# Quantised cross attention over 12808 keys: scores kept in a ring of nine groups, six key ranges resident, part of the loads issued before the stage, third key plane split by lane halves

## The chip, the cores and the metric

The kernel runs as one program on the 8 NeuronCores of a Trainium2 chip, each with its own data in its own memory; the cores do not exchange anything. Each core has a TensorE (matmuls into PSUM), a VectorE, a ScalarE, a GpSimd and a SyncE that issues most DMAs. The metric is the device time of the slowest core in microseconds (us).

## The reference

Two blocks of five sub-layers each, cut down here to the sub-layer that the change touches. `x` is 8 x 64 x 512, `ctx` is 8 x 1601 x 512, so all 512 queries attend to one list of 8 x 1601 = 12808 keys. Queries, keys and values are rounded to steps of 1/127 of a maximum before use, and the attention weights to 1/255.

```python
x = x + _L0_xattn_ref(_layernorm(x), ctx, ...)          # batch attention
x = x + _L0_attn_ref(_layernorm(x), ...)
x = x + _L0_ffn_ref(_layernorm(x), ...)                 # experts
# the sub-layer of the change
def _L1_xattn_ref(x, cond, Wq, bq, Wkv, bkv, Wp, bp):
    B, N, C = x.shape
    H, hd = 16, 32
    q = (x @ Wq + bq).reshape(1, B * N, H, hd)
    kv = (cond @ Wkv + bkv).reshape(1, -1, 2, H, hd)
    k, v = (kv[:, :, 0], kv[:, :, 1])
    ...
    q = _fq_sym(q * scale, axis=-1)
    k = _fq_sym(k, axis=-1)
    v = _fq_sym(v, axis=2)
    attn = softmax(einsum('bhqd,bhkd->bhqk', q, k))
    attn = _fq_unsigned(attn, axis=-1)
    out = einsum('bhqk,bhkd->bhqd', attn, v)
    return out.transpose(...).reshape(B, N, C) @ Wp + bp
x = x + _L1_xattn_ref(_layernorm(x), ctx, ...)
x = x + _L1_attn_ref(_layernorm(x), ...)                # delta rule
x = x + _L1_ffn_ref(_layernorm(x), ...)                 # experts
```

## The kernel before

Every core owns 64 of the 512 query rows. The **front** (from 0 to about 917 us of the profile) computes keys and values of all 12808 tokens in 101 tiles of 128 tokens, woven between the first three sub-layers. A key is held exactly in three bf16 planes; the planes go from SBUF (`k3`) to the core's own HBM, the first two as `kA_d`, the third as `kB_d`, and the values as `v_d` (L311 to L322). The last sub-stage of the front, `quantised_queries`, makes the queries, turns them with TensorE into `qT` and two masked copies `q_sides`, and already scores the first 12 blocks of 512 keys (L1501, L1505, read out at L1530).

The **attention stage** (`cross_attention`, about 919 to 1159 us) treats the 16 heads as 8 pairs. For each pair the keys come back from HBM in seven ranges of 2048 keys (the last has 520) into a ring of 3 places, and the values in six parts of 17 tiles into a ring of 4. A chunk is 1024 keys, 13 chunks a pair, 104 in all; the stage is a loop of 104 steps over chunks, on each engine in a fixed order:

- TensorE at step k scores chunk k + 15 (`score`): for each half of 512 keys one matmul with the first two planes (L1501) and one with the third (L1505). It then transposes the weights of chunk k - 2 (L1711) and multiplies chunk k - 4 with the values (L1727).
- VectorE copies the scores out of PSUM with their maximum (L1789), into one of two buffers of a whole pair (`scores`), copies a quarter of the transposes (L1753) and rounds value parts (L1816). GpSimd scales value parts (L1685).
- ScalarE takes the exponential of groups of two chunks, 7 groups a pair (L1773), and copies the other transposes (L1753).
- SyncE issues the loads in the order of the steps at which they may go: keys of range n wait until the range three before it has been scored (L1490, L1492), value part n until part n - 4 is rounded (L1649).

Behind the scores of the last chunk SyncE loads the output weights (`wp`) and four units of the delta rule's weights into the freed space (L1667, L1907). All of this lies in one SBUF area, `common`, carved by hand: the first score buffer, the key ring, the masked queries.

Key ranges 0 to 2 are issued by SyncE at the start of `quantised_queries` (`begin`), 3 to 5 by ScalarE once early scores have freed their places (`go_on`), range 6 and the first four value parts by SyncE in the attention stage, after the last key store has landed (`keys_stored`, L1641).

The functions that the change touches, and their callers:

Of the kernel before, what the change touches and what calls it, by code (L numbers as in the profile page):

```python
# [21 lines left out]
P = 128  # L22
# [17 lines left out]
class Env:  # L40


    def __init__(self, nc, ctx, ins, out):
# [15 lines left out]
        self.kA_d = nc.dram_tensor("kA_d", [D, 2, KEYS], BF16, kind="Internal").ap()  # L59
# [152 lines left out]
class KeysValues:  # L212
# [90 lines left out]
    def sync(self, sp, j):  # L303
# [11 lines left out]
        if t >= 0 and t == self.group(t // GT)[-1]:  # L315
            g = t // GT
            sp.wait_ge(self.lo_ready, t + 1)
            k0, w = g * GT * P, self.width(g)
            third, at = plane_three(self.env, k0)
            for a in range(3):  # L320
                dst = self.env.kA_d[:, a, k0:k0 + w] if a < 2 else third[:, at:at + w]
                sp.dma_start(dst.rearrange("(g p) k -> p g k", p=P), self.k3[:, g % 2, a, :, 0:w]).then_inc(self.k_stored[g % 2], 16)  # L322
# [11 lines left out]
    def values_stored(self, eng):  # L334
        for i in range(2):
            eng.wait_ge(self.v_stored[i], 16 * len(range(i, self.GROUPS, 2)))
# [966 lines left out]
def quantised_queries(env, kv, loads, events):  # L1303
# [9 lines left out]
    with ExitStack() as ctx:  # L1313
# [9 lines left out]
        wq, bq = carve(env.common[:, loads.EARLY * BANK:KEYS], (ND, D), (D,))  # L1323
        q, s, inv = sb("q", [P, D]), sb("s", [P, H]), sb("inv", [P, H])
        q3 = sb("q3", [P, 3, NP, P], BF16)
        w_loaded, q_full, q3_ready, qT_full, qT_ready, step = sem("w_loaded"), sem("q_full"), sem("q3_ready"), sem("qT_full"), sem("qT_ready"), sem("step")
# [8 lines left out]
        with nc.Block() as block:  # L1335
# [14 lines left out]
            def _(pe):  # L1350
# [14 lines left out]
                pe.wait_ge(q3_ready, 1)  # L1365
                for i in range(3):
                    dst = env.bank[5 + i].bitcast(BF16)
                    for p in range(NP):
                        last = nc.tensor.transpose(dst[:, p * P:(p + 1) * P], q3[:, i, p], env.identb[:])
                    last.then_inc(qT_full, 1)  # L1370
                for k, j in enumerate(dealt[3]):
                    kv.tensor(pe, j)
                    for m in early_chunks(k):
                        if m == 0:
                            pe.wait_ge(qT_ready, 3)
# [3 lines left out]
            def _(act):  # L1379
# [21 lines left out]
            def _(dve):  # L1401
# [8 lines left out]
                st(nc.vector.memset(q3[:], 0.0))  # L1410
# [11 lines left out]
                for u in range(2):  # L1422
                    lanes = slice(u * C, (u + 1) * C)
                    for kind, side in ((0, 0), (0, 1), (1, 0), (2, 1)):
                        last = nc.vector.tensor_copy(q3[lanes, kind, :, u * 2 * HD + side:(u + 1) * 2 * HD:2], by_head[lanes, u])
                last.then_inc(q3_ready, 1)
# [29 lines left out]
class KeyValueLoads:  # L1456
# [4 lines left out]
    RING = 3  # L1461
    EARLY_RANGES = 3
    V_TILES = 17
    V_PARTS = [(t, min(t + 17, KT - 1)) for t in range(0, KT - 1, 17)]
    V_RING = 4
    EARLY = EARLY_RANGES * RANGE // BANK

    def __init__(self, env):
# [7 lines left out]
        self.first_scores = env.common[:, 0:KEYS]  # L1476
        n = self.RING * self.RANGE
        ring = env.common[:, KEYS:KEYS + n // 2 + n // 4].bitcast(BF16)
        self.kA = ring[:, 0:n].rearrange("p (i k) -> p i k", i=self.RING)
        self.kB = ring[:, n:].rearrange("p (i k) -> p i k", i=self.RING)  # L1480
        sides = env.common[:, KEYS + n // 2 + n // 4:KEYS + n // 2 + n // 4 + NP * P].bitcast(BF16)
        self.q_sides = sides.rearrange("p (s a n) -> p s a n", s=2, a=NP)
# [3 lines left out]

    def load_keys(self, sp, n):
# [1056 lines left out]
```

## Time and profile before

| | us |
|---|---|
| median of the 3 runs (1398.86 to 1494.09) | 1442.16 |
| profiled execution, its own time | 1386.41 |
| its span, first to last instruction on the slowest core (core 2) | 1384.7 |
| spans of the eight cores | 1373.1 to 1384.7 |
| busy over the span: TensorE / VectorE / ScalarE / GpSimd | 1199.9 / 967.8 / 461.4 / 513.1 |
| moved by DMA over the span | 286.55 MB, mean 207 GB/s |

The busy shares are means over stages with different limits, so the table alone does not say what the attention stage waits for; that is read from stretches of the trace. All instants are on core 2, counted from the start of its span. "DMA share" is the mean busy share of the core's 16 DMA engines.

### The profile page before, as it was taken

To read this page: it belongs to the slowest core of one execution; us is meant where nothing else is said; L and a number is where in the kernel's file an instruction comes from. 1 tells how busy PE (TensorE), PEld (TensorE's weight loads), DVE (VectorE), ACT (ScalarE), POOL (GpSimd) and SP (SyncE) were. 2 spreads that over 40 slices of the span, in tenths; PEclk is the share of its full clock that TensorE was granted. 3 is DMA by queue.
4 is the path that set the end of the run, shared out by engine and by line. 5 is a ranking of instruction groups with operands and counts; after the bars stand their busy time and mean duration, and the time that the engine had idled before them with its cause. 6 is when DMAs were issued, how large, how long until landed. Compare 5 with 4: busy or idle time off the path is not lost. (4 is left out here: it accounts for less than half of the span.)

```text
span 1384.7 us, 18585 instructions; the slowest of 8 cores (1373.1 to 1384.7 us)
## 1 busy us (share of the span) xinstructions
PE 1199.9 (87%) x6692; PEld 793.1 (57%) x6723; DVE 967.8 (70%) x1956; ACT 461.4 (33%) x724; POOL 513.1 (37%) x457
## 2 busy tenths in 40 slices
PE   6899999999989978997889999856787777888857
PEld 4576675666666756656566566614455553366522
DVE  6678587686686986559785647956788773767831
ACT  3232232232222232222222222215798792731011
POOL 2454343343444544324343334314565561051200
PEclk9999999999999999999899999978999999999969
DMA  9787897988648446432599995489999989985000
GB/s 263 217 244 221 253 268 226 260 201 270 203 115 241 137 122 205 104 90 73 150 304 251 255 276 148 112 178 284 306 320 306 319 278 303 343 250 172 1 5 4
DMA packets 186379, 286.55 MB, mean 207 GB/s; under 512 B 16360, under 2 KB 117352, under 8 KB 186160
## 3 DMA queue, kind: packets, MB, share of 16 engines
q1 hardware_dynamic: 171744, 256.76, 63.8%
q10 hardware_dynamic: 14544, 28.59, 6.6%
q8 instruction: 55, 0.90, 0.3%
q14 instruction: 36, 0.29, 0.1%
HBM read 219.62 MB, written 65.71 MB: 206 GB/s over the span
## 5 line engine op out<-in xcount | busy, mean ns | idle before, releaser
L347 PE MATMUL banks<-kv_w_hi,kv_ctxT_hi 128*128 128x512 f32 x808 | 342.0, 423 | 30.5 <-POOL kv_ctxT_lo L410 17.8
L347 PE MATMUL banks<-kv_w_lo,kv_ctxT_hi 128*128 128x512 f32 x808 | 322.6, 399 | 0.0
L347 PE MATMUL banks<-kv_w_hi,kv_ctxT_lo 128*128 128x512 f32 x808 | 322.2, 399 | 0.0
L425 POOL TENSOR_TENSOR kv_kn<-kv_kn,kv_ks 128x512 f32<-128x512 f32 (+1 forms) x101 | 106.1, 1051 | 372.2 <-DVE kv_kn L475 372.2
L347 PEld LDWEIGHTS banks<-kv_w_hi,kv_ctxT_hi 128*128 128x128 f32 x808 | 156.0, 193 | 95.9 <-issue 48.2
L403 ACT CAST kv_k<-kv_r 128x512 bf16<-128x512 f32 (+1 forms) x101 | 62.1, 615 | 387.3 <-DVE kv_r L483 387.3
L410 POOL TENSOR_TENSOR kv_ctxT_lo<-kv_ctxT,kv_ctxT_hi 128x512 fp32r<-128x512 f32 (+1 forms) x101 | 131.0, 1297 | 144.8 <-ACT kv_ctxT_hi L379 144.8
L347 PEld LDWEIGHTS banks<-kv_w_hi,kv_ctxT_lo 128*128 128x128 f32 x808 | 155.6, 193 | 36.4
L347 PEld LDWEIGHTS banks<-kv_w_lo,kv_ctxT_hi 128*128 128x128 f32 x808 | 156.4, 194 | 28.8 <-issue 1.0
L1685 POOL TENSOR_TENSOR ca_values<-ca_values,ca_v_scale_inv 128x1088 f32<-128x1088 f32 (+1 forms) x48 | 117.7, 2452 | 101.1 <-DVE ca_vq L1816 89.6
L467 DVE TENSOR_TENSOR kv_kn<-banks,kv_bias 128x512 f32<-128x512 f32 (+1 forms) x101 | 69.4, 687 | 107.2 <-PE banks L347 107.0
L430 POOL TENSOR_TENSOR kv_k<-kv_r,kv_k 128x512 bf16<-128x512 f32 (+1 forms) x101 | 117.4, 1162 | 25.2 <-ACT kv_k L403 25.2
L401 ACT CAST kv_k<-banks 128x512 bf16<-128x512 f32 (+1 forms) x101 | 58.7, 581 | 146.8 <-PE banks L364 146.7
L1501 PE MATMUL banks<-common,qT 128*128 128x512 bf16 (+1 forms) x177 | 71.6, 404 | 36.9 <-DMA common<-kB_d 33.4
L457 DVE TENSOR_REDUCE kv_vtop<-kv_values 128x512 f32<-128x2048 f32 (+1 forms) x26 | 97.0, 3731 | 0.5
L1505 PE MATMUL banks<-common 128*128 128x512 bf16 (+3 forms) x216 | 82.3, 392 | 13.6 <-DMA common<-kB_d 6.9
L364 PE MATMUL banks<-ident,kv_kn 128*128 128x128 f32 x404 | 61.5, 275 | 26.6 <-DVE kv_r L483 26.6
L1789 DVE TENSOR_SCALAR_CACHE_REDUCE ca_scores<-banks 128x1024 f32<-128x1024 f32 (+1 forms) x52 | 60.9, 1180 | 25.7 <-PE banks L1505 25.3
L1753 ACT CAST ca_pT<-banks 128x1024 bf16<-128x1024 int16 (+1 forms) x66 | 64.5, 990 | 42.6 <-PE banks L1711 42.4
L364 PEld LDWEIGHTS banks<-ident,kv_kn 128*128 128x128 f32 x404 | 49.1, 141 | 44.8 <-issue 33.7
L1711 PE MATMUL banks<-ident,ca_pint 128*128 128x128 f16 (+1 forms) x808 | 66.2, 225 | 8.0 <-DVE ca_pT L1753 3.2
L1711 PEld LDWEIGHTS banks<-ident,ca_pint 128*128 128x128 f16 (+1 forms) x808 | 55.1, 101 | 30.7 <-issue 10.7
(398 smaller groups left out, 1864.1 us busy)
## 6 DMA issues: line engine op xcount, KB each, us to landing
kv_ctxT<-ctxT SPq DMA_DIRECT2D x50, 512.0 KB, 10.4
v_d<-kv_values SPq DMA_DIRECT2D x25, 1024.0 KB, 5.2
kA_d<-kv_k SPq DMA_DIRECT2D x50, 512.0 KB, 7.8
common<-ctxT SPq DMA_DIRECT2D x24, 1024.0 KB, 14.6
common<-ctx ACTq DMA_DIRECT2D x48, 512.0 KB
common<-kA_d SPq DMA_DIRECT2D x45, 512.0 KB, 6.9
ca_values<-v_d SPq DMA_DIRECT2D x40, 544.0 KB, 6.7
kB_d<-kv_k SPq DMA_DIRECT2D x25, 512.0 KB, 8.9
```

The lines of the kernel that those rows point to most:

```text
L347: last = self.env.nc.tensor.matmul(bank, a[:, c, :], b[:, c, f], start=c == 0 and m == 0, stop=c == ND - 1 and m == 2)
L364: last = nc.tensor.transpose(self.kTbank[:, g * P:g * P + n], self.kn[t % 3][0:n, g * P:(g + 1) * P], ident[0:n, 0:n])
L410: self.env.nc.gpsimd.tensor_tensor(self.c_lo[t % self.SPLITS][:, :, 0:n], self.raw[g % self.RAW][:, :, self.in_load(t)], self.c_hi[t % sel ...
L425: nc.gpsimd.tensor_tensor(heads, heads, repeat(self.ks[j % 2][0:n, 0, :].rearrange("p (h a) -> p h a", a=1), 2, HD), ALU.mult).then_inc(se ...
L430: nc.gpsimd.tensor_tensor(self.k3[:, g % 2, 2, :, self.in_group(t)], self.r1[:, :, 0:n], self.k3[:, g % 2, 1, :, self.in_group(t)], ALU.su ...
L457: st(nc.vector.tensor_reduce(top.rearrange("p (a d) -> p a d", a=NP), self.vt[g % 2][0:n, :, 0:k, :].rearrange("p a t d -> p a d t"), X, A ...
L467: nc.vector.tensor_tensor(kn[0:n, :], self.kbank[j % 2][0:n, :], self.bkv[0:n, 0:D], ALU.add).then_inc(self.k_used, 1)
L1501: self.env.nc.tensor.matmul(dst[:, 0:n], self.env.qT[:, p, :], self.kA[:, i, at:at + n], start=True, stop=False)
L1505: last = self.env.nc.tensor.matmul(dst[:, a - at:b - at], self.q_sides[:, side, p, :], self.kB[:, i, a - side * half:b - side * half], sta ...
L1685: nc.gpsimd.tensor_tensor(v_, v_, repeat(scale, 1, b - a), ALU.mult).then_inc(v_scaled, 1)
L1711: last = nc.tensor.transpose(TB[j % 2].bitcast(F16)[0:n, m * P:(m + 1) * P], pint[(exps_by(p, c) - 1) % 3][:, at + m * P:at + m * P + n].b ...
L1753: op(pT[j % PB][:, 0:nt, :], src[:, 0:nt, :]).then_inc(done, 1)
```

## The change

**Scores.** The two buffers of a pair each become a ring of nine groups of two chunks (`SLOTS`). VectorE, which waited for the exponential of the same chunk two pairs earlier, now waits for the exponential nine groups earlier.

**Keys and values.** The freed space holds six key ranges instead of three, and three of now seven value parts (`V_RING`, `V_EARLY`); the masked queries go. A range is freed six ranges later instead of three, and a value part seven parts later instead of four.

**Where loads are issued.** SyncE issues four ranges at the start of `quantised_queries`. ScalarE issues range 4 and value parts 0 to 2 right after the copy of `qT`, range 5 after the last tile, and then ranges 7 and 8, which are the first two of pair 1. Range 6, value parts 3 to 6 and the rest stay with SyncE in the attention stage.

**Layout of planes.** `kA_d` becomes plane by plane, so that plane 0 of a pair lies in lanes 0 to 63 and plane 1 in lanes 64 to 127, with the query stacked twice in `qT`. The third plane is stored so that even blocks of 512 keys of a range go to lanes 0 to 63 and odd ones to lanes 64 to 127; each is then scored by a matmul over 64 lanes. Each range is loaded by four DMAs over 64 lanes (two with 32 for the last range) instead of two over 128.

**Delta weights.** Of the four units loaded at the end the last one waits for the last exponential, the others for exponential 48 (before: all for 49).

The diff, cut to what the text speaks of:

```diff
...
-                dst = self.env.kA_d[:, a, k0:k0 + w] if a < 2 else third[:, at:at + w]
+                dst = self.env.kA_d[a, :, k0:k0 + w] if a < 2 else third[:, at:at + w]
...
-                for i in range(3):
-                    dst = env.bank[5 + i].bitcast(BF16)
-                    for p in range(NP):
-                        last = nc.tensor.transpose(dst[:, p * P:(p + 1) * P], q3[:, i, p], env.identb[:])
-                    last.then_inc(qT_full, 1)
+                dst = env.bank[7].bitcast(BF16)
+                for p in range(NP):
+                    last = nc.tensor.transpose(dst[:, p * P:(p + 1) * P], q2[:, p].rearrange("p s d -> p (s d)"), env.identb[:])
+                last.then_inc(qT_full, 1)
...
-                for i, to in enumerate((qT[:], loads.q_sides[:, 0], loads.q_sides[:, 1])):
-                    act.wait_ge(qT_full, i + 1)
-                    nc.scalar.copy(to.rearrange("p a n -> p (a n)"), env.bank[5 + i].bitcast(BF16)).then_inc(qT_ready, 1)
+                act.wait_ge(qT_full, 1)
+                nc.scalar.copy(qT[:].rearrange("p a n -> p (a n)"), env.bank[7].bitcast(BF16)).then_inc(qT_ready, 1)
+                kv.keys_stored(act, -(-loads.RANGES[loads.AT_ONCE][1] // P))
+                loads.load_keys(act, loads.AT_ONCE)
+                for n in range(loads.V_EARLY):
+                    kv.values_stored(act, loads.V_PARTS[n][1])
+                    loads.load_values(act, n)
                 for k, j in enumerate(dealt[3]):
                     kv.scalar(act, j)
-                    for r in range(loads.RING, loads.RING + loads.EARLY_RANGES):
-                        if (r - loads.RING + 1) * PER_RANGE - 1 in early_chunks(k):
+                    for r in range(loads.AT_ONCE + 1, loads.FIRST_LATE):
+                        if (r - loads.AT_ONCE + 1) * PER_RANGE - 1 in early_chunks(k):
                             kv.keys_stored(act, -(-loads.RANGES[r][1] // P))
-                            loads.go_on(act, range(r, r + 1))
-                kv.values_stored(act)
+                            loads.load_keys(act, r)
+                loads.go_on(act, range(loads.FIRST_LATE + 1, loads.RING + loads.EARLY_RANGES))
+                kv.values_stored(act, KT)
...
-                st(nc.vector.memset(q3[:], 0.0))
+                st(nc.vector.memset(q2[:], 0.0))
...
-    RING = 3
+    RING = 6
     EARLY_RANGES = 3
+    AT_ONCE = 4
+    FIRST_LATE = NR - 1
+    SLOTS = 9
...
-    V_RING = 4
+    V_RING, V_EARLY = 7, 3
...
-        sp.dma_start(self.kA[:, i, 0:k1 - k0], self.env.kA_d[p * 2 * HD:(p + 1) * 2 * HD].rearrange("h a k -> (h a) k")[:, k0:k1]).then_inc(self.k_loaded[i], 16)
-        third = plane_three(self.env, k0)[0][p * 2 * HD:(p + 1) * 2 * HD].rearrange("h (s k) -> (h s) k", s=2)
-        sp.dma_start(self.kB[:, i, 0:(k1 - k0) // 2], third).then_inc(self.k_loaded[i], 16)
+        dims = slice(p * 2 * HD, (p + 1) * 2 * HD)
+        for a in range(2):
+            sp.dma_start(self.kA[a * 2 * HD:(a + 1) * 2 * HD, i, 0:k1 - k0], self.env.kA_d[a, dims, k0:k1]).then_inc(self.k_loaded[i], 16)
+        third, n = plane_three(self.env, k0)[0][dims], k1 - k0
+        for a in range(2):
+            if self.sides(r) == 2:
+                sp.dma_start(self.kB[a * 2 * HD:(a + 1) * 2 * HD, i, 0:n // 2], third[:, a * n // 2:(a + 1) * n // 2]).then_inc(self.k_loaded[i], 16)
...
+        blocks = [(a, min(BANK, n - a)) for a in range(0, n, BANK)]
+        for a, w in blocks:
+            pe.matmul(dst[:, a:a + w], self.env.qT[:, p, :], self.kA[:, i, at + a:at + a + w], start=True, stop=False)
+        for a, w in blocks:
+            side, begin = divmod(self.third_at(k0 + a), half)
+            lanes = slice(side * 2 * HD, (side + 1) * 2 * HD)
+            last = pe.matmul(dst[:, a:a + w], self.env.qT[lanes, p, :], self.kB[lanes, i, begin:begin + w], start=False, stop=True)
...
-                    for n in range(V_RING):
+                    for n in range(loads.V_EARLY, V_RING):
                         load_values(n)
...
-                        if p >= 2:
-                            dve.wait_ge(exp_done, exps_by(p - 2, c))
+                        group = p * NX + c // XC
+                        if group >= SLOTS:
+                            dve.wait_ge(exp_done, group - SLOTS + 1)
...
```

What stands where, in three places. First ScalarE in `quantised_queries`, from the copy of the turned queries on; before:

```order
L403 CAST kv_k<-kv_r 128x4x128
L1391 COPY qT<-banks 128x1024
L1391 COPY common<-banks 128x1024 x2
L401 CAST kv_k<-banks 128x4x128
L403 CAST kv_k<-kv_r 128x4x128
```

and now:

```order
L404 CAST kv_k<-kv_r 128x4x128
L1390 COPY qT<-banks 128x1024
L1511 DMA common<-kA_d 64x2048 x2
L1515 DMA common<-kB_d 64x1024 x2
L1539 DMA common<-v_d 128x1088 x3
L402 CAST kv_k<-banks 128x4x128
```

Two copies are gone, and seven DMA issues stand ahead of the next tile's cast.

Second, SyncE at the start of the attention stage; before, with four value parts ahead of the first range of pair 1:

```order
L1490 DMA common<-kA_d 128x520
L1492 DMA common<-kB_d 128x260
L1649 DMA ca_values<-v_d 128x1088 x4
L1656 DMA ca_values_last<-v_d 8x8x64
L1910 DMA dr_small<-in_delta_small 128x338
L1490 DMA common<-kA_d 128x2048
L1492 DMA common<-kB_d 128x1024
```

and now, where the range that follows is the third of pair 1:

```order
L1511 DMA common<-kA_d 64x520 x2
L1517 DMA common<-kB_d 32x520 x2
L1539 DMA ca_values<-v_d 128x1088 x2
L1539 DMA ca_values<-v_d 128x960
L1539 DMA ca_values<-v_d 128x1088
L1689 DMA ca_values_last<-v_d 8x8x64
L1946 DMA dr_small<-in_delta_small 128x338
L1511 DMA common<-kA_d 64x2048 x2
L1515 DMA common<-kB_d 64x1024 x2
```

The value parts are numbers 3 to 6 instead of 0 to 3, and each range takes four issues.

Third, TensorE in one step of the loop; before:

```order
L1501 MATMUL banks<-common,qT 128x512
L1505 MATMUL banks<-common 128x512
L1501 MATMUL banks<-common,qT 128x512
L1505 MATMUL banks<-common 128x512
L1711 MATMUL banks<-ident,ca_pint 128x128 x8
L1727 MATMUL banks<-ca_vq,ca_pT 128x64 x8
```

and now, with a neighbouring step's rows around it:

```order
L1533 MATMUL banks<-common,qT 128x512 x2
L1745 MATMUL banks<-ident,ca_pint 128x128 x8
L1529 MATMUL banks<-common,qT 128x512 x2
L1533 MATMUL banks<-common,qT 128x512 x2
L1745 MATMUL banks<-ident,ca_pint 128x128 x8
L1761 MATMUL banks<-ca_vq,ca_pT 128x64 x8
```

The two matmuls of the third plane (L1533) now follow each other, one on each half of the lanes.

## Rows read from the trace of the kernel before

**Rows 1.** Stretches of core 2: engines' busy us (count), TensorE clock, DMA share, GB/s.
```profile
883.00:893.00 10.00, 10.00 (x49) 8.26 (x48) 9.54 (x13) 5.05 (x7) 4.45 (x4) 1.00 0.29 97
893.00:903.00 10.00, 4.87 (x15) 1.70 (x14) 9.12 (x19) 1.82 (x3) 3.35 (x3) 0.75 0.04 11
925.00:1122.00 197.00, 147.91 (x1641) 98.19 (x1668) 155.48 (x294) 150.24 (x159) 106.69 (x44) 0.93 0.96 305
950.00:1120.00 170.00, 133.45 (x1572) 92.05 (x1601) 139.46 (x264) 141.84 (x150) 102.56 (x43) 0.95 0.98 315
```

**Rows 2.** The same columns, two stretches of 10 us within the attention stage.
```profile
1030.00:1040.00 10.00, 8.64 (x111) 6.04 (x111) 9.45 (x19) 10.00 (x11) 6.59 (x4) 1.00 0.99 361
1040.00:1050.00 10.00, 6.44 (x79) 4.73 (x79) 7.09 (x14) 7.05 (x9) 7.12 (x3) 0.91 0.93 263
```

**Rows 3.** DMA queue of SyncE from 925 to 1122: packets, MB, share.
```profile
q1 hardware_dynamic: 21186, 59.88, 95.4%
```

**Rows 4.** Waits from 925 to 1150: engine, line, releaser: us, times, longest.
```profile
PE banks L1501 <- DMA common<-kB_d: 33.4, 19, 8.6
...
PE banks L1505 <- DMA common<-kB_d: 6.9, 6, 2.4
```

**Rows 5.** TensorE in order of time: start, us, instruction, idle before it and its releaser.
```profile
940.43 0.61 PE L1501 MATMUL banks<-common,qT 128*128 128x512 bf16 x1 [8.57 <-DMA common<-kB_d]
...
1122.09 0.39 PE L1501 MATMUL banks<-common,qT 128*128 128x512 bf16 x1 [1.54 <-DMA common<-kB_d]
```

**Rows 6.** SyncE in order of time, around the start of the attention stage.
```profile
907.67 9.68 SPq L322 DMA_DIRECT2D kB_d<-kv_k  x1
924.26 0.34 SPq L1490 DMA_DIRECT2D common<-kA_d  x1
```

**Rows 7.** TensorE, one step of the attention stage at full rate.
```profile
1010.08 0.38 PE L1501 MATMUL banks<-common,qT 128*128 128x512 bf16 x1
1010.29 0.38 PE L1505 MATMUL banks<-common 128*128 128x512 bf16 x1
...
1011.62 0.38 PE L1501 MATMUL banks<-common,qT 128*128 128x512 bf16 x1
```

**Rows 8.** Groups by line and shape: count, busy us, mean ns, idle before.
```profile
L1753 ACT CAST ca_pT<-banks 128x1024 bf16<-128x1024 int16 x62 | 61.8, 1009 | 37.1 <-PE banks L1711 37.1
...
L1789 DVE TENSOR_SCALAR_CACHE_REDUCE ca_scores<-banks 128x1024 f32<-128x1024 f32 x48 | 58.2, 1221 | 25.7 <-PE banks L1505 25.3
...
L1773 ACT ACTIVATE ca_pint<-ca_scores,ca_bias,q_scale 128x2048 int16<-128x2048 f32 x24 | 50.3, 2096 | 0.2 <-PE banks L1711 0.2
...
L1816 DVE TENSOR_SCALAR ca_vq<-ca_values 128x1088 bf16<-128x1088 f32 x40 | 29.0, 724 | 6.8 <-POOL ca_values L1685 6.7
...
L1753 DVE CAST ca_pT<-banks 128x1024 bf16<-128x1024 int16 x34 | 23.2, 687 | 3.3 <-PE banks L1711 3.2
```

**Rows 9.** TensorE: matmuls that use part of the array, and one that follows.
```profile
871.66 2.74 PE L1362 MATMUL banks<-common,ca_nxT 128*64 128x512 f32 x12
...
927.01 1.96 PE L1740 MATMUL banks<-ca_pint,ca_ones 128*128 128x512 f32 x4 [1.40 <-DVE ca_pint L1824]
...
1112.60 0.20 PE L1727 MATMUL banks<-ca_vq_last,ca_pT 8*128 8x64 bf16 x1
1112.95 0.38 PE L1505 MATMUL banks<-common 128*128 128x512 bf16 x1 [0.16 <-issue]
```

**Rows 10.** VectorE, then ScalarE, near the query's transposes.
```profile
873.42 1.34 DVE L1410 MEMSET q_q<- 128x1536 uint32 x1 [0.27 <-issue]
...
878.13 1.85 DVE L1425 CAST q_q<-q_q 64x256 bf16<-64x256 f32 x8
...
885.56 1.93 ACT L1391 COPY common<-banks 128x1024 bf16<-128x1024 bf16 x2
887.37 0.61 ACT L401 CAST kv_k<-banks 128x512 bf16<-128x512 f32 x1
```

**Rows 11.** One DMA issue of ScalarE near the end of the front.
```profile
903.54 0.92 ACTq L1492 DMA_DIRECT2D common<-kB_d  x1
```

More of the change, by code:

```diff
@@ L332, in keys_stored, with values_stored @@
             eng.wait_ge(self.k_stored[i], 48 * len(range(i, groups, 2)))
-    def values_stored(self, eng):
+    def values_stored(self, eng, tiles):
         for i in range(2):
-            eng.wait_ge(self.v_stored[i], 16 * len(range(i, self.GROUPS, 2)))
+            eng.wait_ge(self.v_stored[i], 16 * len(range(i, -(-tiles // self.GT), 2)))
     def project(self, j, bank, side):
@@ L1374, in _ @@
                         if m == 0:
-                            pe.wait_ge(qT_ready, 3)
+                            pe.wait_ge(qT_ready, 1)
                         loads.early_scores(pe, m)
@@ L1423, in _ @@
                     lanes = slice(u * C, (u + 1) * C)
-                    for kind, side in ((0, 0), (0, 1), (1, 0), (2, 1)):
-                        last = nc.vector.tensor_copy(q3[lanes, kind, :, u * 2 * HD + side:(u + 1) * 2 * HD:2], by_head[lanes, u])
-                last.then_inc(q3_ready, 1)
+                    for side in range(2):
+                        last = nc.vector.tensor_copy(q2[lanes, :, side, u * HD:(u + 1) * HD], by_head[lanes, u])
+                last.then_inc(q2_ready, 1)
                 by_pair = s[:].rearrange("p (a u) -> p u a", u=2)
@@ L1497, in score @@
     def score(self, dst, p, k0, n):
-        r = k0 // self.RANGE
-        i, at, half = (p * self.NR + r) % self.RING, k0 - self.RANGES[r][0], (self.RANGES[r][1] - self.RANGES[r][0]) // 2
-        self.env.nc.tensor.matmul(dst[:, 0:n], self.env.qT[:, p, :], self.kA[:, i, at:at + n], start=True, stop=False)
-        for side in range(2):
-            a, b = max(at, side * half), min(at + n, (side + 1) * half)
-            if a < b:
-                last = self.env.nc.tensor.matmul(dst[:, a - at:b - at], self.q_sides[:, side, p, :], self.kB[:, i, a - side * half:b - side * half],
-                                                 start=False, stop=b == at + n)
@@ L1509, in begin, with load_values @@
+        return last
+    def load_values(self, eng, n):
+        (p, i), slot = divmod(n, len(self.V_PARTS)), n % self.V_RING
+        a, b = self.V_PARTS[i]
+        eng.dma_start(self.v_places[slot][:, 0:b - a, :], self.env.v_d[p, :, a:b, :]).then_inc(self.v_loaded[slot], 16)
     def begin(self, sp, kv):
-        for r in range(self.RING):
+        for r in range(self.AT_ONCE):
             kv.keys_stored(sp, -(-self.RANGES[r][1] // P))
@@ L1589, in cross_attention @@
         sv, rsv = sb("v_scale", [P, D]), sb("v_scale_inv", [P, D])
-        v_area = sb("values", [P, V_RING * VT * 2 * HD])
-        vin = v_area[:].rearrange("p (i t d) -> p i t d", i=V_RING, t=VT)
+        v_area = sb("values", [P, (V_RING - loads.V_EARLY) * VT * 2 * HD])
+        loads.v_places += carve(v_area[:], *[(VT, 2 * HD)] * (V_RING - loads.V_EARLY))
+        vin = loads.v_places
         wp, bp = carve(env.common[:, delta_weights.FIRST * ND * delta_weights.UW:], (ND, D), (D,))
@@ L1598, in ab @@
                 return sb(name, shape, dt, c=actx)
-            scores = [loads.first_scores, ab("scores1", [P, KEYS])[:]]
+            SLOTS, GW = loads.SLOTS, XC * CW
+            more = ab("scores", [P, SLOTS * GW - EARLY * BANK])
+            scores = carve(loads.first_scores, *[(GW,)] * loads.EARLY_RANGES) + carve(more[:], *[(GW,)] * (SLOTS - loads.EARLY_RANGES))
             v_last, vq_last = ab("values_last", [KR, D]), ab("vq_last", [KR, D], BF16)
@@ L1610, in cross_attention @@
             pT = [ab(f"pT{i}", [P, CT, P], BF16) for i in range(PB)]
-            k_loaded, v_loaded = loads.k_loaded, [sem(f"v_loaded{i}") for i in range(V_RING)]
+            v_loaded = loads.v_loaded
             v_last_loaded, v_last_scaled, v_last_ready = sem("v_last_loaded"), sem("v_last_scaled"), sem("v_last_ready")
@@ L1658, in _ @@
                     for k in range(-1, STEPS):
-                        for n in range(first_late + 1, NP * NR):
+                        for n in range(RING + loads.EARLY_RANGES, NP * NR):
                             if max(last_chunk(n - RING) - AHEAD, -1) == k:
@@ L1698, in score @@
                             pe.wait_ge(s_out, g - 1 - EARLY_CH)
-                        for a in range(0, n, BANK):
-                            last = loads.score(s_ps[g % 2][:, a:a + BANK], p, k0 + a, min(BANK, n - a))
-                        last.then_inc(s_full, 1)
+                        loads.score(s_ps[g % 2], p, k0, n).then_inc(s_full, 1)
                     def transposed(j):
```

61 lines of the change are left out of this document (38 added, 23 removed).

## The prediction

> **What bounds the kernel now.** I read first the busy shares by stretch. In the attention stage, from 950 to 1120 us, TensorE, VectorE and ScalarE are each busy for some 133 to 142 of 170 us, so none of them fills it; the DMA share there is 0.98 at 315 GB/s [rows 1]. Then the waits: TensorE stands 33.4 us ahead of its first matmul of a range and 6.9 us ahead of the second, both for the landing of a third key plane, the last DMA of a range [rows 4]. The longest of these, 8.57 us, ends at 940.43, when the first range of pair 1 lands; one of 1.54 us still ends at 1122.09, at the sixth range of the last pair [rows 5]. So from 925 to 1122 the stage moves at the pace of its load stream: 59.88 MB on SyncE's queue in 197 us, a mean of 305 GB/s [rows 1, 3].
>
> A check on that: a pair needs 64 x 12808 keys x 3 planes x 2 bytes = 4.92 MB and 100 tiles x 128 x 64 values x 4 bytes = 3.28 MB, together 8.20 MB, which at 305 GB/s is 26.9 us. From 940.43 to 1122.09 TensorE goes through 88 chunks, 2.06 us each, 26.8 us per pair [rows 5]. The two agree.
>
> The engines could go faster. A TensorE step that waits for nothing is 1.54 us, 20.0 us per pair of 13 chunks [rows 7]. VectorE has for a pair 13 score copies at 1.22, 6 roundings at 0.72 and 3.25 transposes at 0.69: at most 22.4 us. ScalarE has 6.25 exponentials at 2.10 and 9.75 copies at 1.01: 23.0 us [rows 8]. The stream's 26.9 us stands above all three, and what the change does to the stream is what counts.
>
> **The change part by part.**
>
> *Loads issued before the stage.* DMA is nearly idle from 883 to 893 (97 GB/s at a share of 0.29) and from 893 to 903 (11 GB/s) [rows 1]. There ScalarE now issues one range, 0.79 MB, and three value parts, 1.67 MB; 2.46 MB at 305 GB/s are 8 us, which those 20 us hold. Its three ranges near 903 to 910 stay three. Against before the stage finds landed, or on the way, two more ranges (7 and 8, 1.57 MB) and three more value parts (1.67 MB; parts 3 to 6 take the place of 0 to 3). So 3.24 MB leave the stretch from 925 to 1122: 59.88 becomes 56.64 MB, and 3.24 / 0.305 = **10.6 us** go.
>
> *The deeper rings.* Before, a range may be issued when the range three before it has been scored, so at most two are on their way; now five may be, and value parts run seven ahead instead of four. The stall of 8.57 us at 940.43 goes with the first two ranges of pair 1, but it is no gain on top: during it the stream was already running, and the sum counts the stream. What the rings give is that it never runs dry. Its share was 0.96 from 925 and 0.98 from 950; 305 / 0.96 and 315 / 0.98 are 318 and 321 GB/s at a full share, and I take 320. Then 56.64 / 0.320 = 177.0 us instead of 56.64 / 0.305 = 185.7: **8.7 us**. From below, the rate stays at 305 and this is 0. From above, single stretches show 361 GB/s [rows 2]; 56.64 / 0.361 = 156.9 us would give 28.8 us, and the engines would then decide instead (second rival). I take the middle value because it comes from 170 us of stream and the upper one from 10.
>
> The start of the stream stays where it is: SyncE waits in the stage until the last key store has landed, and issues its first load at 924.26 [rows 6].
>
> *Third plane by lane halves.* A matmul of 512 columns takes 0.21 us from start to start [rows 7]. No row of before shows two matmuls on different halves of the lanes. The nearest above and below are these: matmuls that use half of the columns start every 2.74 / 12 = 0.23 us, whole ones of the same type every 1.96 / 4 = 0.49 us, so halves of the array do run side by side; and the matmul that follows one of 8 lanes stands 0.16 us behind it for nothing but issue [rows 9]. So a chunk costs TensorE between 0.21 less and, with two such gaps, 0.32 more: 17.3 to 24.2 us per pair. The stream needs 8.20 / 0.320 = 25.6 us, so it hides either; 0 in the sum. If that cover went, TensorE at 24.2 would be the bound, 1.2 us above ScalarE.
>
> *Four DMAs of half the lanes per range.* Bytes and rows of a range stay as they are, so 0; at worst the stream's rate suffers (third rival). SyncE issues 34 loads per pair instead of 20; at 0.34 us each [rows 6] they are 11.6 of 25.6 us, hidden.
>
> *The ring of nine groups.* At step k VectorE writes chunk k + 15; its group now has to wait for an exponential issued one to three steps earlier, where before it was some twelve steps. ScalarE and VectorE run at the same step, so most of these are over in time; the tight one is the chunk at which a pair begins, whose exponential was issued one step before. One such wait per pair is at most an exponential, 2.10 us [rows 8]. Queued behind it on VectorE are the transposes' copies and the rounding, and TensorE waits for the score bank. The cover is the stream's 25.6 us less ScalarE's 23.0, so 0; without it up to 7 x 2.1 = 14.7 us.
>
> *The front.* VectorE clears a third of what it cleared (1.34 us, so 0.9 less) and makes four copies instead of eight (1.85 us, 0.9 less); ScalarE saves 1.93 us of two copies and gets seven DMA issues ahead of the cast at 887.37 [rows 10], at 0.34 [rows 6] to 0.92 us each [rows 11], 2.4 to 6.4 us. The next tile's chain therefore moves by -1.8 to +2.7 us net of VectorE's saving. Behind it the front ends with a store issue that holds SyncE for 9.68 us from 907.67, while its queue drains [rows 6], and the ranges of ScalarE go out in that stretch as before. I take 0, with -2 to +3 for the range.
>
> *The end.* After the last score come 15 steps bound by the exponentials, and four units of delta weights; the last of these now waits for the last exponential, while three units and the output weights are still on their way. 0.
>
> **The sum.** 10.6 + 8.7 = 19.3 us off the profiled execution's 1386.4 (span 1384.7 and 1.7 around it): **1367.1 us**, a ratio of 0.986. The stream's 56.64 MB then end at 925 + 177 = 1102 instead of 1122. The lowest of the three runs, 1398.9, stands 0.9% above the profiled execution, the median 4.0%. I carry the ratio to the lowest, which is the one that the profiled execution resembles: **1379 us**. Carried to the median it would be 1422.
>
> **The rivals.**
>
> *The rate does not rise.* The share of 0.96 to 0.98 is then as full as it gets and 305 GB/s what eight cores at once are given; only the earlier bytes count: 1386.4 - 10.6 = 1375.8. For it: the share is near 1 already. Against: the swing between 361 at a share of 0.99 and 263 at 0.93 [rows 2].
>
> *The stream stops being the bound.* With two ranges there, the loop can start when pair 0's scores end, near 932, instead of at 940.43. If the stream then delivers at 347 GB/s or more, ScalarE decides: 88 chunks at 23.0 / 13 = 1.77 us end at 1088 instead of 1122, 34 us less: 1352. In favour is only the 361 of one stretch; 170 us of 315 stand against it. [...]
>
> *Half-lane loads slow the stream, slower than before.* Place: each key range from range 6 on. Price: 56.64 MB over the lower rate. It decides from 56.64 / 196.3 = 289 GB/s downwards, where the earlier bytes are used up (59.88 / 0.305 = 196.3); at the 263 GB/s of a poor stretch [rows 2] the stream needs 215.4 us, 19.1 more than before: 1405.5. For it: twice the DMAs and smaller ones. Against: the same rows of the same length, and the queue never empty. [...]
>
> *The ring's wait.* If VectorE waits as long as an exponential at each pair and at another two chunks, 6.3 us per pair against a cover of 2.6, 3.7 us per pair are left, 26 us over seven, and the time is 1393.
>
> **How the numbers follow.** The forecast has 0.50, the rate that stays 0.19, the engines as bound 0.17, slower loads 0.09, the ring's wait 0.05. As to the range, I leave out little: its low end is the engines' 1352 in the profile's own terms; its high end takes in the slower loads (1405.5, at the lowest run's level 1418) and the forecast at the level of the shown median, 1422. That the three runs spread by 95 us is what makes it wide. Two per cent, about what a measurement of this kernel can tell from no change, are 27.7 us of the profiled execution. Faster by more needs a stream above some 336 GB/s: the engines' case and a tenth of the forecast's, 0.22. Slower by more needs one below 253: 0.04. The rest, 0.74, is within.
>
> **What would show it.** In the changed kernel's trace the wait ahead of pair 1's first range should be gone; DMA share from 925 to the last score 0.99 or 1.00 at 315 to 325 GB/s; waits for key loads still there, though later and fewer; last score near 1105; the two matmuls over half the lanes starting together, with no effect on the stage; the front's end within 3 us. The prediction is wrong if the stage shows no key waits at all (the engines bound it), if the rate falls below 300, or if VectorE's waits for exponentials appear among the longest.

## The result, and the profile after

The changed kernel takes 1444.5 us (median of 4 runs, 1435.4 to 1518.7), the kernel before 1422.1 (4 runs, 1398.9 to 1494.1): a ratio of **1.028, 95% interval 1.017 to 1.038**. It is slower, though the interval leaves open whether by more than 2%; 0.986 was forecast. The ratio leaves out runs in which some cores ran at a lower clock than the others, and where few whole runs are left, spans of cores with a mean granted clock of 0.94 or more are used below.

The profiled execution took 1446.7 us. Its slowest core, 5, has a span of 1445.0, that of before, core 2, has 1384.7; the 60.3 us between them lie here, read from the order of time on SyncE and TensorE:

| stretch | before, core 2 | after, core 5 | more |
|---|---|---|---|
| start to the stage's first load by SyncE | 924.3 | 928.1 | 3.8 |
| first load to the last score | 201.4 | 249.4 | 48.0 |
| last score to the delta rule's first transpose | 38.0 | 38.6 | 0.6 |
| from there to the end | 221.1 | 229.0 | 7.9 |

All eight cores agree on the second row: 194.4 to 201.4 us before (median 197.2), 233.3 to 249.7 after (median 240.3). The last row goes with core 5's clock: a granted mean of 0.80 from 1216 us on, against 0.90 on core 2 before; the changed kernel's core 2, at 0.89, needs 221.8 us there.

The stretches answer to [rows 1]. First core 2 of the changed kernel, with the two idle stretches of the front (columns: busy us and count of TensorE, its weight loads, VectorE, ScalarE and GpSimd, then granted clock, DMA share, GB/s):

```profile
883.00:893.00 10.00, 5.64 (x26) 4.08 (x25) 8.33 (x10) 1.79 (x3) 1.79 (x2) 1.00 0.83 289
893.00:903.00 10.00, 8.28 (x21) 2.69 (x22) 7.97 (x19) 2.07 (x5) 3.35 (x3) 0.52 0.34 115
...
925.00:1122.00 197.00, 137.80 (x1438) 76.70 (x1464) 135.11 (x255) 131.97 (x138) 95.46 (x40) 0.89 1.04 247
950.00:1120.00 170.00, 115.79 (x1209) 65.44 (x1230) 110.89 (x208) 111.72 (x116) 78.90 (x34) 0.87 1.04 245
```

The front's idle stretches now carry loads, 289 and 115 GB/s where 97 and 11 stood. In the attention stage the DMA share rose from 0.96 to 1.04, and the rate fell from 305 to 247 GB/s: by their share the DMA engines are full (a value above 1 is read so), and they move a fifth less. Per busy engine that is 20 GB/s before (305 / (0.96 x 16)) and 15 after. This is what to see: **a full share says that the engines are occupied, not that they move all they could.** From 940 to 1120 the eight cores move 232 to 247 GB/s, before 307 to 315.

SyncE's queue on core 2 from 925 to 1122, against [rows 3], 48.4 MB where 59.9 went through:

```profile
q1 hardware_dynamic: 18098, 48.39, 103.9%
```

TensorE's waits for keys on core 2 from 925 to 1160 (us, times, longest) have grown by half: 62.3 us in 34 waits, against 33.4 + 6.9 = 40.3 us in 25 waits on the two lines of [rows 4]:

```profile
PE banks L1529 <- DMA common<-kB_d: 62.3, 34, 4.2
```

Core 5 in order of time, against [rows 5] and [rows 7]. VectorE's copies tell which range TensorE waits for at 943.82. The copy of 520 columns at 933.89 is the last chunk of pair 0; four chunks of pair 1, its first two ranges, follow from 935.08 to 938.57:

```profile
933.89 0.70 DVE L1824 TENSOR_SCALAR_CACHE_REDUCE ca_scores<-banks 128x520 f32<-128x520 f32 x1
...
935.08 1.23 DVE L1824 TENSOR_SCALAR_CACHE_REDUCE ca_scores<-banks 128x1024 f32<-128x1024 f32 x1
...
938.57 1.22 DVE L1824 TENSOR_SCALAR_CACHE_REDUCE ca_scores<-banks 128x1024 f32<-128x1024 f32 x1
```

So the wait ahead of pair 1's first range is gone, and one of 5.38 us stands ahead of its third range, the first that SyncE loads in the stage for this pair. The last wait is 1.99 us at 1169.40, ahead of the fifth range of the last pair, where it was the sixth before. The other rows show a chunk's four score matmuls at full clock (1.00 granted from 1164 to 1167.4), two over all lanes, two over 64, and the next instruction:

```profile
943.82 1.04 PE L1529 MATMUL banks<-common,qT 128*128 128x512 bf16 x2 [5.38 <-DMA common<-kB_d]
...
1165.71 0.59 PE L1529 MATMUL banks<-common,qT 128*128 128x512 bf16 x2
1166.23 0.39 PE L1533 MATMUL banks<-common,qT 64*128 64x512 bf16 x2
1166.56 0.62 PE L1745 MATMUL banks<-ident,ca_pint 128*128 128x128 f16 x8
...
1169.40 1.03 PE L1529 MATMUL banks<-common,qT 128*128 128x512 bf16 x2 [1.99 <-DMA common<-kB_d]
```

SyncE on core 5, against [rows 6]: the last store's issue no longer holds it for 9.68 us, but the wait for the store's landing ends no earlier here (928.05). Over the eight cores the stage's first load comes at 913 to 929 us, with a median of 924.3 (before 918 to 925, 923.3). The third row is the third range of pair 1:

```profile
910.63 1.71 SPq L323 DMA_DIRECT2D kB_d<-kv_k  x1
928.05 1.08 SPq L1511 DMA_DIRECT2D common<-kA_d  x2
...
933.26 1.09 SPq L1511 DMA_DIRECT2D common<-kA_d  x2
```

### The profile page after: what moved, and what is told of

Read it like the earlier page. It is cut to its first block and busy times, and to the rows that moved or that the text cites. A ratio compares the mean times of both kernels' runs of the same rounds, so it can differ in the third digit from the quotient of the medians.

```text
span 1445.0 us, 18687 instructions; the slowest of 8 cores (1406.8 to 1445.0 us)
## 1 busy us (share of the span) xinstructions
PE 1248.3 (86%) x6699; PEld 799.8 (55%) x6699; DVE 967.8 (67%) x1952; ACT 460.7 (32%) x722; POOL 512.1 (35%) x457
## 5 line engine op out<-in xcount | busy, mean ns | idle before, releaser
L1529 PE MATMUL banks<-common,qT 128*128 128x512 bf16 x208 | 76.1, 448 | 73.9 <-DMA common<-kB_d 71.4
L1824 DVE TENSOR_SCALAR_CACHE_REDUCE ca_scores<-banks 128x1024 f32<-128x1024 f32 (+1 forms) x67 | 78.7, 1183 | 66.8 <-PE banks L1533 66.0
L1721 POOL TENSOR_TENSOR ca_values<-ca_values,ca_v_scale_inv 128x1088 f32<-128x1088 f32 (+1 forms) x27 | 65.8, 2438 | 72.2 <-DVE ca_vq L1851 72.2
L1745 PE MATMUL banks<-ident,ca_pint 128*128 128x128 f16 (+1 forms) x808 | 74.9, 244 | 6.6 <-ACT ca_pT L1787 3.1
L1721 POOL TENSOR_TENSOR common<-common,ca_v_scale_inv 128x1088 f32<-128x1088 f32 (+1 forms) x21 | 51.5, 2454 | 81.1 <-DVE ca_vq L1851 69.2
L2152 PE MATMUL banks<-dr_products,ident 128*128 128x256 f32 x256 | 76.2, 449 | 1.3 <-DVE dr_tmp L2447 1.1
```

The source lines that it names most:

```text
L1529: pe.matmul(dst[:, a:a + w], self.env.qT[:, p, :], self.kA[:, i, at + a:at + a + w], start=True, stop=False)
L1721: nc.gpsimd.tensor_tensor(v_, v_, repeat(scale, 1, b - a), ALU.mult).then_inc(v_scaled, 1)
L1745: last = nc.tensor.transpose(TB[j % 2].bitcast(F16)[0:n, m * P:(m + 1) * P], pint[(exps_by(p, c) - 1) % 3][:, at + m * P:at + m * P + n].b ...
L1824: nc.vector.tensor_scalar(scores[group % SLOTS][:, c % XC * CW:c % XC * CW + n], s_ps[g % 2][:, 0:n], 1.0, None, ALU.mult, ALU.max, accum_ ...
L2152: last = nc.tensor.matmul(row_ps[t % 3][:, i * HH * L:(i + 1) * HH * L].rearrange("p (h j) -> p h j", h=HH), env.ident[:, i * C + t:i * C ...
```

## The experiments

My theory after the result: transfers that write lanes 0 to 63 or 64 to 127 alone slow the stream. The rivals: twice the number of transfers; 64 rows in one; the planes' new place in memory; more loads under way at once. Each run is read by two numbers, medians over eight cores: the rate from 940 to 1120, and the time from the stage's first load by SyncE to the last score. The window of the rate is fixed, so a core that begins its stage later than 940, as some do in the runs with half columns, every fourth lane, a middle half, the third plane in halves, planes by turns, and without the early loads, shows a rate that is too low; the time does not suffer from this.

| kernel | GB/s | us |
|---|---|---|
| before | 312 | 197 |
| changed | 244 | 240 |
| before, all keys in halves | 244 | 250 |
| before, all keys in alternate lanes | 313 | 197 |
| before, all keys in half the columns | 296 | 204 |
| before, alternate lanes, planes apart in memory | 310 | 198 |
| changed, planes by turns in memory | 244 | 236 |
| changed, halves from two queues | 248 | 237 |
| before, planes in halves | 250 | 246 |
| before, planes in quarters of neighbouring lanes | 250 | 243 |
| before, planes in quarters of every fourth lane | 300 | 205 |
| before, planes in lanes 0-31, 32-95, 96-127 | 284 | 216 |
| before, third plane in halves | 284 | 215 |
| whole transfers, rings and early loads kept | 324, 318 | 181, 184 |
| the same without the early loads | 317 | 192 |

**Halves, alternate lanes, columns.** Three edits of the kernel before, each with two transfers where one was (the third plane's alike). They are written together here, `cols(a)` stands for half `a` of the columns, and in all code below the semaphores behind a transfer are left out:

```diff
-        sp.dma_start(self.kA[:, i, 0:k1 - k0], planes)
+        for a in range(2):
+            sp.dma_start(self.kA[a * 64:(a + 1) * 64, i, 0:k1 - k0], planes[a * 64:(a + 1) * 64])   # halves
+            sp.dma_start(self.kA[a::2, i, 0:k1 - k0], planes[a::2])                                 # or: alternate
+            sp.dma_start(self.kA[:, i, cols(a)], planes[:, cols(a)])                                # or: columns
```

> The kernel before with one edit: each of the two key transfers of a range becomes two, one for lanes 0 to 63 and one for lanes 64 to 127, with the same rows to the same places. Theory (half-lane transfers slow the stream): 240 GB/s in place of 310, so the 59.88 MB of the stretch take 250 us instead of 195: 40 to 55 us more, 1.03 to 1.04 of the kernel before. Rival (deeper ring or new layout of the planes): no change within 0.5%.

> The kernel before with each key transfer made two of 64 lanes, but of alternate lanes (even, odd) instead of the lower and the upper half: same count, same bytes and rows per transfer. [...] Rival (64 rows in a transfer, or twice the number of transfers, is what costs): 1.03 to 1.04 as with the halves.

> The kernel before with each key transfer made two of 128 lanes and half the columns (rows of 2 KB and 1 KB in place of 4 KB and 2 KB): the count of transfers of the changed kernel with all lanes in each. Theory (lanes): within 1% of the kernel before. Rival (the count of transfers costs): 1.03 or more; if the shorter rows cost, between the two.

Core 2 from 940 to 1120, halves first, then alternate lanes:

```profile
940.00:1120.00 180.00, 120.69 (x1257) 79.52 (x1278) 116.55 (x215) 112.63 (x117) 81.03 (x34) 0.89 1.03 248
```

```profile
940.00:1120.00 180.00, 140.71 (x1704) 97.88 (x1732) 150.29 (x285) 150.27 (x161) 109.72 (x46) 0.97 0.96 315
```

The halves alone, without any other part of the change, give its rate and its share: 1457.0 us where before took 1383.7 to 1400.2. Alternate lanes, with as many transfers of as many rows, cost nothing: 1.004 (0.994 to 1.015). So neither the count nor the 64 rows are it. Half columns cost 7 us in the stage, so the shorter rows or the count have a small price. Four cores of this run began their stage at 957 to 961 us; the four that began by 927 moved 302 to 306 GB/s.

**The rows' place in memory.** Two runs cross it with the lanes: the changed kernel's memory with alternate lanes, and the memory of before with halves.

```diff
-            sp.dma_start(self.kA[a * 2 * HD:(a + 1) * 2 * HD, i, 0:k1 - k0], self.env.kA_d[a, dims, k0:k1])
+            sp.dma_start(self.kA[a * 2 * HD:(a + 1) * 2 * HD, i, 0:k1 - k0], self.env.kA_d[dims, a, k0:k1])   # changed kernel
...
+            sp.dma_start(self.kA[a::2, i, 0:k1 - k0], self.env.kA_d[a, dims, k0:k1])                          # kernel before
```

> The kernel before with the planes kept apart in memory, as the change keeps them, and each key transfer made two of 64 alternate lanes (even lanes from the first plane, odd ones from the second; the third plane's likewise). The rows that a transfer reads are now those of the changed kernel, only the lanes that it writes differ. Theory (the neighbouring lanes cost): 305 to 315 GB/s between 940 and 1120 us and 194 to 201 us from the first load of the stage to the last score, as before the change. Rival (the place of the rows in memory costs): 230 to 250 GB/s and 235 us or more.

> The changed kernel with the two planes by turns in memory, row by row, as before the change; each half-lane transfer then reads every second row, as the alternate lanes' did at 315 GB/s, and still writes 64 neighbouring lanes. Theory (the lanes cost): 230 to 250 GB/s, 230 us or more from the first load to the last score, as the changed kernel. Rival (the rows' place in memory costs): 300 GB/s or more, and the time under that of the kernel before.

The first ran at 310 GB/s and 1.004 of before (0.997 to 1.011), the second at 244. It is the lanes written, not the rows read.

**One transfer with two outer dimensions.** The attempt to load both planes at once into the changed kernel's lanes:

```diff
-        for a in range(2):
-            sp.dma_start(self.kA[a * 2 * HD:(a + 1) * 2 * HD, i, 0:k1 - k0], self.env.kA_d[a, dims, k0:k1])
+        sp.dma_start(self.kA[:, i, 0:k1 - k0], self.env.kA_d[:, dims, k0:k1])
...
+            sp.dma_start(self.kB[:, i, 0:n // 2], third.rearrange("h (s k) -> s h k", s=2))
```

> The changed kernel with one edit: each key range is loaded by one 128-lane transfer for the two planes and one for the third, into the same lanes and columns, in place of two 64-lane transfers each. Theory (half-lane transfers slow the stream: it moved 232 to 247 GB/s after the change where it moved 307 to 315 before): the rate between 940 and 1120 us comes back to 305 to 320 GB/s, and with the 3.2 MB that the front now takes the time falls to 1365 to 1390 us, 0.975 to 0.99 of the kernel before. Rival (the rate fell for another part: the deeper ring with its loads of 20 us in flight, or the planes' new place in memory): rate stays at 230 to 250 GB/s and the time at 1.02 to 1.035 of the kernel before.

The third plane's transfer has the same form. The time is 1998 us at the lowest. Core 5 from 1060 to 1100:

```profile
1060.00:1100.00 40.00, 14.59 (x104) 7.10 (x104) 9.71 (x15) 7.71 (x8) 4.95 (x2) 0.61 0.13 51
```

A share of 0.13 is what two of sixteen engines would give (0.13 x 16 = 2.1). The source is two planes of 64 rows; that the transfer is dealt out by these two is my estimate from that share, and no run varies their number. The run told nothing on the theory; to load the changed kernel's lanes whole, the layout of before had to come back with the loads.

**Whole transfers with the rings.** The changed kernel with loads, layout and masked queries of before, and so one value part fewer in ring and front; then the same without the additional loads of the front, which SyncE then issues in the stage; then the first again.

```diff
-    V_RING, V_EARLY = 7, 3
+    V_RING, V_EARLY = 6, 2
...
+        sp.dma_start(self.kA[:, i, 0:k1 - k0], self.env.kA_d[p * 2 * HD:(p + 1) * 2 * HD].rearrange("h a k -> (h a) k")[:, k0:k1])
+        sp.dma_start(self.kB[:, i, 0:(k1 - k0) // 2], third)
...
-                for n in range(loads.V_EARLY):              # second kernel only
-                    loads.load_values(act, n)
-                loads.go_on(act, range(loads.FIRST_LATE + 1, loads.RING + loads.EARLY_RANGES))
```

> The changed kernel with its loads taken back to 128 lanes: planes interleaved by lane in memory as before, one transfer for the planes and one for the third of each range, the third plane scored over all lanes with masked queries as before; kept are the ring of nine score groups, the six key ranges and the loads in the front (two value parts instead of three, a value ring of six instead of seven, since the masked queries take one place). Theory (the lane halves of the transfers are the whole loss): the rate between 940 and 1120 us is 305 to 325 GB/s and the time 0.98 to 0.995 of the kernel before, as the sum of the prediction's first two terms had it (0.986). Rival (the deeper rings or the ring of groups cost something too): 1.00 or more, with waits of VectorE on exponentials or a rate below 300 GB/s.

> The kernel of the run with full lanes and deeper rings, without the additional loads of the front: two value parts (1.1 MB) and two key ranges (1.6 MB) are issued by SyncE after the last key store, as before the change. First term of the prediction: 2.7 MB more in the stretch at 320 GB/s, the last score 8 us later than with them, 0.006 of the time; the rate stays at 318 to 327 GB/s, since that is the deeper ring's. Rival (the loads of the front only move work to a place where something else waits for it): no difference between the two.

> The kernel with 128-lane transfers, deeper rings and the loads of the front a second time, for the interval: 0.98 to 0.99 of the kernel before, 318 to 327 GB/s, 182 us from the first load to the last score where the kernel before takes 194 to 201.

Core 2 of the first kernel, from 940 to 1120, in its first run:

```profile
940.00:1120.00 180.00, 151.00 (x1799) 102.65 (x1799) 150.62 (x285) 155.39 (x165) 113.72 (x47) 0.95 0.97 320
```

Its ratio is 0.984 (0.952 to 1.016) and 0.993 (0.987 to 1.000), the lowest times 1367.6 and 1372.3 against 1383.4 and 1385.5 of before; both intervals reach 1, so these ratios alone do not show a gain. Closer is the mean span of the cores at 0.94 or more, by groups of four (0 to 3 or 4 to 7), where the three kernels were measured together: 1378.1 us before (20 groups), 1367.4 with the rings alone (6), and 1364.4 with the front's loads too (15). So the rings give 10.7 us, and the front's loads 3.0. Of the 10.7 only 4.8 lie in the stage (197.2 - 192.4), and the rest mostly ahead of it: from the last key store's issue to the stage's first load 15.6 us pass before and 11.0 with the rings alone (medians over eight cores). In the stage the front's loads give 8.4 us (192.4 - 184.0), but the stage begins later with them. SyncE's last key store and first load of the stage, without them and with them, both core 2:

```profile
906.86 0.67 SPq L322 DMA_DIRECT2D kB_d<-kv_k  x1
919.49 0.34 SPq L1498 DMA_DIRECT2D common<-kA_d  x1
```

```profile
904.41 0.63 SPq L322 DMA_DIRECT2D kB_d<-kv_k  x1
921.31 0.34 SPq L1502 DMA_DIRECT2D common<-kA_d  x1
```

12.6 us from the store's issue to the load without them, 16.9 with them (medians over eight cores 11.0 and 15.9). Near that store ScalarE issues three ranges, from 902.9 to 906.5, where without them it issues one, at 905.3. From 905 to 915 ScalarE's queue takes 74.2% of the DMA engines' time and SyncE's, which has the store, 39.2%; without them it is 21.8% and 91.0%. SyncE waits 11.9 us for the store's landing, without them 8.3 (core 2). My reading is that the store shares the engines with these loads, and the stage waits for it; no run moves them alone.

**Which lanes.** Four edits of the kernel before, on the planes' transfer alone, written together here, and one on the third plane's, which is not shown:

```diff
-        sp.dma_start(self.kA[:, i, 0:k1 - k0], planes)
+        for lanes in (slice(0, 64), slice(64, 128)):                        # halves
+        for lanes in [slice(32 * a, 32 * a + 32) for a in range(4)]:        # or: quarters
+        for lanes in [slice(a, None, 4) for a in range(4)]:                 # or: every fourth lane
+        for lanes in (slice(0, 32), slice(32, 96), slice(96, 128)):         # or: a middle half
+            sp.dma_start(self.kA[lanes, i, 0:k1 - k0], planes[lanes])
```

> The kernel before with the planes' transfer of each range made two, lanes 0 to 63 and 64 to 127; the third plane's stays whole. The measure for the next run and for the quarters (32 neighbouring lanes: 243 us from the first load to the last score; every fourth lane: 205; before: 197). [...] Theory B (the rate goes with the number of neighbouring lanes): 215 us or less.

> The kernel before with one edit: the planes' transfer of each range becomes four of 32 neighbouring lanes; the third plane's stays whole. By the halves' run the keys moved at some 215 GB/s where whole ones move at 310 (8.2 MB a pair at 245 GB/s take 33.5 us, of which the values' 3.28 MB at 310 take 10.6). [...] Theory B (the rate goes with the number of neighbouring lanes): 107 GB/s, 160 us more, 1.11. Rival (nothing but the halves' own pairing costs): no change.

> The kernel before with the planes' transfer of each range made four of 32 lanes, every fourth lane, where the run of the quarters had 32 neighbouring ones (240 to 262 GB/s, 246 us from the first load to the last score). Theory (it counts how the lanes of a transfer are spread, not how many they are): 300 to 315 GB/s and 195 to 205 us. Rival (transfers of 32 rows are slow by themselves): 240 to 262 GB/s again.

> The kernel before with the planes' transfer of each range made three: lanes 0 to 31, 32 to 95 and 96 to 127; the third plane's stays whole. [...] Theory B (neighbouring lanes as such): 235 to 245 us, as with halves and quarters.

> The kernel before with the third plane's transfer of each range made two, lanes 0 to 63 and 64 to 127; the planes' stays whole. All in halves take 250 us from the first load to the last score, the planes alone in halves 246, before 197. Theory A (each byte in a half costs the same): the third plane's 13 MB cost half of the planes' 26 MB: 24 us, 221 us. Theory B (the loss is the planes' alone, since the two runs lie only 4 us apart): 201 us or less.

Halves and quarters cost the same, 49 and 46 us in the stage; every fourth lane costs 8, about what half columns do; where the middle 64 lanes go as one block, and only the outer 32 on each side as quarters, 19 remain. So a block of 64 neighbours that straddles lane 64 moves faster than one that ends there (216 us in the stage with its two outer blocks of 32, against 246), and 32 neighbours are no slower than 64 (243 and 246 us). Why it goes by the place of a block is not shown: the runs tell which sets of lanes cost, not what happens to them on the way. Timed, quarters were 1.038 of before (1.003 to 1.073), every fourth lane 1.014 (1.002 to 1.027), the middle half 1.022 (0.994 to 1.050). The third plane's halves alone cost 18 us, between the 24 and the 4 that the two theories had; the planes' cost 49, both 52: the two do not add up, and I have no run that says why.

**Two queues.** ScalarE issues the upper halves of the changed kernel in the stage, after its work of the same step:

```diff
-                                load_keys(n)
+                                load_keys(n, (0,))
...
+                                act.wait_ge(s_full, last_chunk(n - RING) + 1 - EARLY_CH)
+                                loads.load_keys(act, n, (1,))
```

> The changed kernel with one edit: in the attention stage SyncE issues the transfers of lanes 0 to 63 alone, and ScalarE, after its work of the same step, those of lanes 64 to 127; count, size and places stay. [...]

```profile
940.00:1120.00 180.00, 124.29 (x1311) 69.83 (x1334) 116.95 (x217) 119.51 (x126) 83.65 (x36) 0.85 1.04 247
...
q1 hardware_dynamic: 10658, 30.86, 73.1%
q10 hardware_dynamic: 5956, 13.31, 30.8%
```

The last two rows are the queues of SyncE and ScalarE: packets, MB, share. On core 2, 247 GB/s, where the changed kernel has 246: halves issued from two queues, both busy in that stretch, do not bring the rate back. Over the eight cores it is 248 and 244 GB/s, and 237 and 240 us from the first load to the last score.

## Why the prediction was wrong

**The step that failed** is "Four DMAs of half the lanes per range. Bytes and rows of a range stay as they are, so 0". Bytes and rows did stay; what changed is which lanes one transfer writes. At the 244 GB/s that the stage got, the prediction's own formula has 56.64 / 0.244 = 232 us instead of 196.3, 36 more; measured are 43 (240.3 - 197.2). The third rival was this case. I gave it 0.09, since the rows kept their length and the queue never ran empty; neither argument touches the lanes, and the end of its price, 263 GB/s, came from a poor 10 us of whole transfers, which is no bound for another kind. Nor are two transfers in place of one the price: in alternate lanes they cost nothing (1.004).

**What bounds the kernel**: held. The stage moved at the pace of its stream, before and after: TensorE's waits for keys on core 2 come to 40.3 and 62.3 us.

**The deeper rings**, 8.7 us at 320 GB/s: the rate came once the transfers were whole (317 without the early loads, 324 and 318 with them), but the near total of 10.7 us is partly luck. The stage gained 4.8 us. The 305 GB/s that I started from is a mean from 925 on and takes in the stage's beginning; from the 312 of 940 to 1120 my formula gives 4.5 us. Some 5 us more come from the wait for the last key store, 11.0 us where 15.6 were, and I had the stream's start as fixed.

**Loads ahead of the stage**, 10.6 us: mis-sized. Without the third value part, 2.7 MB are left, worth 8.4 at 320 GB/s; the stage shows 8.4, the whole kernel 3.0. The start was said to stay at 924; it does (median 923.3 before, 924.3 after), but the wait for the last key store, which I took as fixed, is 11.0 us with the deeper rings alone, and with the early loads it is 15.9 again. Both terms together came to 13.7 us (1378.1 - 1364.4), where 17.1 were due.

**Third plane by lane halves, on TensorE**: 0 held. The four matmuls of a chunk take 0.85 us (1165.71 to 1166.56), as four at 0.21 did; the two over 64 lanes overlap (both lie within 0.39 us, two over all lanes within 0.59, and the next instruction starts 0.33 us after the first, not 0.42), and the first pays a gap of about that gain (it starts 0.52 us after the two over all lanes begin, not 0.42).

**The ring of nine groups**: 0 held. VectorE's waits for exponentials come to 0.7 us, once, on core 5, and to none on core 2.

**The front and the end**: held in the median, where the stage's start moved by 1.0 us; on the slowest core it moved by 3.8, outside the -2 to +3. The end moved by 0.6 there. The lower bound of the next tile's shift, -1.8, should have been -1.3 (2.4 - 1.93 - 1.8); nothing hangs on it.

**What would show it**: I named a rate below 300 as the sign that I was wrong, and it came. A share of 0.99 or 1.00 was to be the sign of 315 to 325 GB/s; the share came at 1.04, without the rate. The wait ahead of pair 1's first range did go, as said, but only to its third range: 5.38 us in the changed kernel, and 3.72 in the second run of the one with whole transfers (core 2, row below). The waits for keys were to be fewer. With whole transfers they are, 20 of 27.6 us in all in that run, against 25 of 40.3 before; with halves there are 34 of 62.3 (all on core 2, from 925 on).

```profile
935.07 0.61 PE L1515 MATMUL banks<-common,qT 128*128 128x512 bf16 x1 [3.72 <-DMA common<-kB_d]
```

## What to carry to other kernels

Where a load stream sets the pace, cost a split transfer by the lanes that it writes, not by its bytes: halves at lane 64, or blocks of 32, took the stage's stream from 312 to between 244 and 250 GB/s, alternate lanes left it at 313. Read rate and share together; here a share that rose while the rate fell was the sign of the poorer transfers. When a load is moved to an earlier place, look for the store that the next stage waits for: 8.4 us gained in the stage left 3.0 in the kernel.

## What I had not expected of the hardware

- Transfers of 32 neighbouring lanes cost no more than those of 64 (243 and 246 us in the stage).
- 64 lanes in one transfer can cost nothing: alternate ones ran at 313 GB/s, where neighbouring ones ran at 244.
- Two queues with one half each moved no more than one with both (248 and 244 GB/s).
- A source with two planes as its outer dimension ran at 51 GB/s and a share of 0.13.
- With whole transfers, deep rings and the front's loads a core's stream held 314 to 327 GB/s for 180 us on all eight cores at once, at a share of 0.96 to 0.98.
